# First scales of x moved from GpSimd to VectorE, first own piece loaded before the last x chunk, and new orders on every engine

**Trace summary.** One profiled execution on the slowest core, in us unless ns is written; L12 is line 12 of the kernel. 1 busy time (PEld: TensorE's weight loads), 2 busy tenths in 40 slices (PEclk: granted clock), 3 DMA queues, 4 the chain that ended last, 5 costly groups with the idle time before them and its releaser, 6 DMA issues.

```text
span 148.9 us, 2567 instructions; the slowest of 8 cores (140.7 to 148.9 us)
## 1 busy us (share of the span) xinstructions
PE 112.3 (75%) x932; PEld 82.4 (55%) x932; DVE 109.6 (74%) x278; ACT 80.8 (54%) x99; POOL 87.9 (59%) x114
## 2 busy tenths in 40 slices
PE   0000000949999999989979999999998999899960
PEld 0000000233455445569869888888886999588640
DVE  1554999299958995997199329498998988987280
ACT  3019429999999973638185527099200604854300
POOL 8184488820007248938798999898896991550000
PEclk9999999999999999999999999999999999999997
DMA  4999989999982799999999999532100000000021
GB/s 111 267 229 280 388 241 260 352 343 356 332 319 79 207 290 251 310 348 284 332 347 322 312 334 386 204 73 76 43 4 0 0 4 0 0 4 0 2 98 54
DMA packets 4879, 29.22 MB, mean 196 GB/s; under 512 B 656, under 2 KB 1568, under 8 KB 3312
## 3 DMA queue, kind: packets, MB, share of 16 engines
q0 software_dynamic: 1728, 15.25, 31.9%
q1 hardware_dynamic: 3136, 13.76, 29.2%
HBM read 28.49 MB, written 0.52 MB: 195 GB/s over the span
## 4 chain that ended last, share of the span: by engine, by line
DVE 31%; PE 24%; DMA 22%; issue 13%; SPq 5%; ACT 1%; DVEq 0%; POOLq 0%
PE bank L427 15%; DMA stage<-own_t 13%; DMA stage<-adj_rows,index 8%; PE bank L401 5%; SPq L275 4%; DVE rows L750 3%; PE bank L381 3%; DVE adj L750 2%; DVE scale L909 2%; DVE x L881 2%; DVE inv L716 2%; DVE newton L714 2%; DVE adj L873 2%; DVE bn L884 2%; DVE newton L715 1%
## 5 line engine op out<-in xcount | busy, mean ns | idle before, releaser
L347 PE MATMUL bank<-adj,hsplit 128*128 128x512 fp8e5 x128 | 33.1, 418 | 26.2 <-DVE adj L750 26.2
L427 PE MATMUL bank<-adj,hsplit 128*128 128x256 fp8e5 (+2 forms) x512 | 47.7, 248 | 0.0
L603 ACT ACTIVATE zero_out<-stage 128x4096 fp8e5<-128x4096 f32 (+1 forms) x11 | 39.8, 3615 | 11.7 <-DMA stage<-adj_rows,index 11.4
L427 PEld LDWEIGHTS bank<-adj,hsplit 128*128 128x128 f16 x512 | 40.5, 96 | 5.8 <-issue 0.4
L347 PEld LDWEIGHTS bank<-adj,hsplit 128*128 128x128 f16 x128 | 13.4, 109 | 42.3 <-issue 31.2
L750 DVE TENSOR_SCALAR rows<-stage 128x4096 fp8e5<-128x4096 f32 (+1 forms) x7 | 19.2, 2740 | 11.0 <-DMA stage<-adj_rows,index 11.0
L1165 POOL DMA_INDIRECT stage<-adj_rows,index x7 | 10.5, 1504 | 23.4 <-DVE index L853 22.4
L1135 POOL TENSOR_TENSOR byte_sum<-byte_sum,adj 128x512 uint32<-128x512 uint32 x10 | 18.1, 1807 | 1.6 <-DVE adj L873 1.1
L401 PE MATMUL bank<-w,sums 128*128 128x256 f32 (+1 forms) x60 | 14.9, 385 | 0.5 <-ACT sums L621 0.5
L621 ACT ACTIVATE sums<-bank 128x256 f32<-128x256 f32 (+3 forms) x10 | 3.3, 382 | 21.7 <-PE bank L427 18.1
L595 ACT ACTIVATE x_ring<-x_ring,shift,scale 128x256 f32<-128x256 f32 x16 | 8.3, 587 | 10.6 <-POOL shift L1159 10.6
(11 more groups left out here) (120 smaller groups left out, 157.6 us busy)
## 6 DMA issues: line engine op xcount, KB each, us to landing
stage<-own_t SPq DMA_DIRECT2D x4, 1024.0 KB, 25.6
stage<-own_t SPq DMA_DIRECT2D x2, 2048.0 KB, 27.1
x_ring<-x_all SPq DMA_DIRECT2D x4, 512.0 KB, 8.6
adj<-x_all SPq DMA_DIRECT2D x3, 512.0 KB, 12.1
w<-w_in SPq DMA_DIRECT2D x2, 256.0 KB, 22.2
x<-x_all SPq DMA_DIRECT2D x1, 512.0 KB, 12.8
out<-x SPq DMA_DIRECT2D x1, 256.0 KB, 2.1
out<-x SPq DMA_DIRECT2D x2, 128.0 KB, 2.7
```

What stands on the lines that cost most here:

```text
L347: product = nc.tensor.matmul(own_banks[q][:], hsplit[:, b, part, q * P:(q + 1) * P], own8[:, b, :], start=b == 0 and part == 0, stop=b == ...
L427: product = nc.tensor.matmul(sel_banks[g % 2][q][:, 0:rows], hsplit[:, b, part, q * P:(q + 1) * P], group8[g][:, b // 4, :, b % 4], start= ...
L603: nc.scalar.activation(zero_out[0:values.shape[0], 0:values.shape[1]], values, ACT.Exp, scale=ZERO_SCALE, accum_out=count, saturate=False) ...
```

**Old kernel.**

| what | before |
|---|---|
| median of 3 runs | 150.01 us (149.79 to 151.65) |
| the profiled execution | 150.68 us, span 148.9 us on its slowest core (core 6) |
| spans of the 8 cores | 140.7 to 148.9 us |
| TensorE products busy | 112.3 us (75%) |
| VectorE busy | 109.6 us (74%) |
| GpSimd busy | 87.9 us (59%) |
| ScalarE busy | 80.8 us (54%) |
| chain that ended last | VectorE 31%, TensorE 24%, DMA 22%, issue 13% |
| TensorE busy in 0 to 26.2 us | 0.00 us |
| TensorE busy in 80 to 100 us | 20.00 us of 20.00 |

**Reference program.**

```python
# x (4096, 256), adj (4096, 4096) of zeros and ones, about 2 per row on average, W and b small
h = relu(layernorm(x))
x = x + concat_heads(adj @ (h @ W0[head])) + b
h = relu(layernorm(x))
A = adj + I
d = rsqrt(A.sum(axis=1))
x = x + relu(((A * d[:, None] * d[None, :]) @ h) @ W1)
```

**Change tried.** The scales of the first batch of x (blocks 0 to 3) are computed by VectorE: a first guess from the bits of the number and three Newton steps, the helper that layer 2 already uses. GpSimd keeps the other four batches. The first own piece is loaded before the last x chunk; the third x chunk is no longer loaded after the sixth, and the second weight moves to the end. The call lists of all engines are put in other orders. The diff, cut to what lies in the first half and at the end (the lists of the middle change in the same manner):

```diff
 # SyncE
             load_x(0)
             load_x(1)
-            load_x(5)
             load_x(2)
             load_x(3)
+            load_x(4)
+            load_x(5)
+            load_bias()
+            load_x(6)
+            load_own(0)
+            load_x(7)
+            load_own(1)
+            load_w(0, w0_in)
+            load_own(2)
+            load_own(4)
+            load_own(3)
+            load_own(5)
             load_w(1, w1_in)
-            load_x(4)
-            load_x(6)
-            load_x(7)
-            load_own(0)
-            load_bias()
-            load_own(1)
-            load_own(2)
-            load_own(3)
-            load_own(4)
-            load_own(5)
-            load_w(0, w0_in)
 # TensorE
-            own_products(0, 2)
+            own_products(0, 4)
             positions(0)
-            own_products(2, 11)
+            own_products(4, 10)
             positions(1)
-            own_products(11, 12)
             list_nodes(0)
-            own_products(12, 14)
+            own_products(10, 14)
             list_nodes(1)
-            own_products(14, 27)
+            own_products(14, 26)
             positions(2)
...
-            layer1_products(4)
             w_product(0, 4, 0, 9)
             w_product(0, 4, 1, 10)
+            layer1_products(4)
             layer1_products(5)
...
-            sum_flag()
             layer1_products(0)
...
             layer1_products(10)
+            sum_flag()
 # ScalarE
+            own_zeros(0)
             normalise0(3)
-            own_zeros(0)
             own_zeros(1)
 # VectorE
             statistics0(0)
+            scales0(0)
             statistics0(1)
             statistics0(2)
             statistics0(3)
+            statistics0(4)
             low_parts0(0)
-            statistics0(4)
+            low_parts0(1)
             own_ones(0)
             own_ones(1)
             find_reached(0)
             find_needed(0)
-            low_parts0(1)
             low_parts0(2)
+            own_ones(2)
             place(0)
-            own_ones(2)
             find_reached(1)
-            low_parts0(3)
             find_needed(1)
-            low_parts0(4)
             make_hot(0)
             place(1)
+            low_parts0(3)
             indices(0)
+            low_parts0(4)
             make_hot(1)
...
             scales1(2)
-            judge()
             epilogue0(9)
             epilogue0(10)
             moments1(3)
             scales1(3)
-            raise_flag()
+            judge()
             low_parts1(3)
             copy_half(0, 1)
+            raise_flag()
 # GpSimd
+                pool.wait_ge(norm0_ready, n)
...
-            scales0(0)
             scales0(1)
...
             gather(0)
+            add_bias(0)
             gather(1)
             gather(2)
+            add_bias(1)
+            gather_own(0)
+            gather_x(1)
             gather_x(0)
-            gather_x(1)
```

**After the run.** Change in run time: +2.2%.

The changed kernel takes 153.52 us (median of 5 runs, 152.36 to 154.01) against 151.46 us before (5 runs): a ratio of 1.0221 with a 95% interval of 1.0168 to 1.0274. It is slower, clear of the noise; whether by more than 2% the interval leaves open. The mean of the changed kernel's five runs, 153.34 us, over 1.0221 gives about 150.0 us for the runs before that count; this is why the ratio is larger than that of the two medians.

What follows compares the result with a forecast made beforehand. The prediction took TensorE to bound the kernel from its first product to nearly its end. A 0.9 us loss less a 3 us gain took about 2.1 us off 150.01, giving 147.9 us, range 145.0 to 150.8.

Steps and rivals of the forecast that it cites:

- About 3 us of gain where the own products end: TensorE's first blocks: the 2.20 us wait goes and fewer products run slowly, about 3 us gained despite a later first product.
- The way to a slower time: At the start: first product past 29 us, first row gather no earlier; 3 us lost there, 0.9 at the end, 153.9 us.
- The first list may come 3 us earlier: Near the start: loads ahead of the own pieces are 0.25 MB shorter, first list of rows perhaps about 3 us earlier.
- About 0.9 us at the end: At the end: the first layer-1 product no longer fills the wait for the last sums, costing about 0.9 us.
- The time of the first scales is paid for by VectorE's idle time: At the start: scales on VectorE, estimated 2.6 us, paid for by its 2.85 us idle time and the chunk's earlier arrival.

**Why the prediction was wrong.**

The forecast was 147.9 us, 2.1 us less than before: 3 us gained where the own products end, 0.9 us lost at the end. Measured was a ratio of 1.0221, about 3.3 us more. Of the 5.4 us between the two, 3 are the gain that did not come.

**Main cause.** The order of calls leaves TensorE with one new stand, at its first weight product, and a longer one, at the last sums. With the last list of nodes put back ahead of the gathered tile's conversion, and the first layer-2 products (`layer1_products(4)`) put back into the wait for the last sums, the ratio falls from 1.0221 to 1.0078: some 2.1 us of the 3.3. With the last x chunk loaded ahead of the first own piece as well it is 1.0022 (0.9996 to 1.0049): another 0.8 us. What is left of the change, the Newton steps on VectorE among it, neither gains nor loses beyond 0.5%. The changed kernel was timed in another session than these two; each ratio is to runs of the kernel before in its own session, which averaged about 150 us in both.

**"About 3 us of gain where the own products end": wrong, this term failed.** The forecast added up what TensorE would save in its first blocks, with TensorE's first product at 28 us, and carried the sum on to the end of the own products. The group products, which follow the own products, began on the four slower cores at 65.6 us on average, against 65.3 before, and on the faster ones at 61.6 against 60.0. The savings themselves were seen rightly: the wait for the first positions went, and 40 products ran in 5.23 and 5.34 us where 44 had taken 17 with the stop between. Two things took them away. The first product came at 30.3 to 31.1 us on the slower cores, not at 28: VectorE stood 2.2 to 3.4 us there for the last chunk, behind 1 MB of own rows, and had left the first conversion behind that wait. I had seen the wait and priced it too low. And an earlier start is not carried on whole: with the chunk loaded first and both stands taken out, the first product came at 27.3 to 27.5 us, earlier than the forecast had it, and the group products still began at 64.4 us, 0.9 us and not 3 ahead of the kernel before. On the way TensorE then stood 0.64 to 0.76 us for the second positions and 0.63 to 1.15 us for the conversion of the first gathered tile, both work of VectorE, which the forecast left out.

**The way to a slower time: near the measurement by luck.** The forecast named 153.9 us for a first product past 29 us together with a first gather that comes no earlier, and the changed kernel's median is 153.52. The first product did slip past 29 us, but the first gather came earlier (44.51 against 45.75 us on the slowest cores), and the 3 us were not lost there: the group products began 0.3 us later. The loss came mostly behind that point, from the two stands.

**"The first list may come 3 us earlier": it came 1.2 us earlier** (44.04 against 45.28 us, slowest cores), and the others later: the second at 56.49 against 53.72, the third at 69.70 against 65.44.

**Missed altogether: the third list.** The diff showed the exchange in VectorE's list and I did not follow it. The last list of nodes now waits for the conversion of a gathered tile that lands at 66.2 to 67.4 us on the slower cores; TensorE's first weight product stands 1.7 to 2.6 us for it. Put on the kernel before alone, this exchange gave 1.025 (1.005 to 1.045). With the layer-2 product put back the ratio was 1.0133, with the list put back as well 1.0078: 0.8 us for the list, though the two intervals overlap. It is less than the stand, as about half of that returns at once as a wait of 1.0 to 1.2 us for the conversion that has moved back.

**"About 0.9 us at the end": right in kind.** With the layer-2 product alone put back the ratio was 1.0133 in place of 1.0221, 1.3 us; the two intervals overlap, so this does not tell 1.3 from 0.9.

**"The time of the first scales is paid for by VectorE's idle time": held.** ScalarE began to normalise at 10.15 us against 10.48 before. With the scales back on GpSimd the first product came 0.6 us earlier on average on the slower cores, and so did the chunk of x that VectorE waits for.

**What stays open.** Even with all three orders put back, the group products on the slower cores begin about 0.9 us earlier than in the kernel before, and the time does not follow. TensorE then stands 1.9 us on average at its transposes, nearly all of it for VectorE's conversions and copies, where it stood 0.8 before. That VectorE's order in the middle eats the rest is read from these waits; it was not tried.

**What to carry to other kernels.**

When every engine runs a fixed list, check each line that the diff moves past a call that waits for a DMA: whatever stands behind it inherits that landing time, and another engine may wait for just that. Price a start by the core that gets the least bandwidth, not by the mean, and ask which later wait would take up what it gains. A stand that is taken away is worth only what the next wait does not give back: here about half.

**What the runs showed of the hardware.**

The two cores of a pair did not share evenly: in the first 27 us one had 289 to 297 GB/s and the other 242 to 262 in the pairs of both kernels, and which core was the slow one changed (core 2 was fast and core 3 slow in the changed kernel, the reverse in the kernel before). The Trainium skill, HBM Reference, "Specifications (TRN2)", says that the two cores of a domain share its bandwidth and that each gets about 358 GB/s when both stream. One faster and one slower core in each of the four pairs, in both kernels, fits a share by pairs; equal shares do not fit, neither core reached 358 GB/s, and here the measured shares decide.

TensorE of core 3 in the changed kernel did next to nothing from 68 to 70 us (0.03 us busy, in its stand of 2.15 us at the first weight product). Shortly after it, core 3 was granted half the clock for a while (windows: span, busy us of PE, PEld, DVE, ACT, POOL, then the granted clock, DMA share and GB/s):

```profile
72.00:74.00 2.00, 2.00 (x9) 1.44 (x9) 0.27 (x2) 0.87 (x1) 1.73 (x2) 0.50 1.02 340
...
76.00:78.00 2.00, 2.00 (x32) 1.96 (x30) 2.00 (x3) 0.85 (x2) 1.82 (x3) 1.00 1.02 311
```

A clock of 0.50 is the level of 1.2 GHz; TensorE was busy all of those 2 us and did 9 products, where the other three slow cores did 22 to 25 in the same 2 us. Those had stood 1.68 to 2.57 us at the same place and kept 1.00, one of them with 0.00 us busy from 68 to 70 us. So here a stand of this length was followed by the lower clock on one core of four; what decides it, these runs do not show.
